# Stops inside a group's gathers, and an earlier store, in the first layer of a graph kernel

## The edit

GpSimd's gathers of a group, from group 5 on, are cut in two parts (13 and 12), and in the steps with visits in three (10, 8 and 7). Between parts GpSimd waits until TensorE has done stage 8 of the builds of the same step (in steps with visits stage 5, and then stage 10). The store of the counts waits for the last eviction alone, and no longer for the first sum of rows in the next step as well.

```diff
--- before.py
+++ after.py
@@ -251,6 +251,8 @@
 
             c0, c1 = PART[h]
             sp.dma_start(counts[:, k % 4, c0:c1, :].rearrange("p c s -> p (c s)"), group_counts(k, h)).then_inc(l_load[k % 4][h], 16)
+
+        MID, MID_V = ((13, 8),), ((10, 5), (18, 10))
 
         def layer_0():
 
@@ -752,9 +754,6 @@
                                     sp.dma_start(v_counts[:, i, :, :].rearrange("p c s -> p (c s)"), group_counts(v, 0)).then_inc(z_vload, 16)
                             if builds(g):
                                 sp.wait_ge(z_counts[BP - 1], g + 1)
-                                sp.sem_inc(s_mark, 1)
-
-                                sp.wait_ge(z_sum[0], g + 1)
                                 sp.dma_start(stash[g % 2][g // 2], stage[:, g % 2, :, :].rearrange("p c m -> p (c m)")).then_inc(z_stash[g % 2], 16)
                         turns(sp, step)
                         for k in range(2):
@@ -778,11 +777,18 @@
 
                                     gp.wait_ge(z_sum[1], g - 3)
                                     gp.sem_inc(s_mark, 1)
+                                j = 0
                                 if g >= 5:
 
                                     gp.wait_ge(z_agg, g - 1)
                                     gp.sem_inc(s_mark, 1)
-                                gathers(gp, 0, J, x[:, :], rows[:, slot, :, :], src_t[:, slot, :], z_rows[slot])
+                                    for until, stage_n in (MID_V if T_VISIT <= g < T_VISIT + NV // VG else MID):
+                                        gathers(gp, j, until, x[:, :], rows[:, slot, :, :], src_t[:, slot, :], z_rows[slot])
+                                        j = until
+
+                                        gp.wait_ge(z_built[stage_n], g + 1)
+                                        gp.sem_inc(s_mark, 1)
+                                gathers(gp, j, J, x[:, :], rows[:, slot, :, :], src_t[:, slot, :], z_rows[slot])
                         turns(gp, step)
 
                     @block.scalar
```

## The computation

```python
def _L0_gnn_ref(node_feat, edge_feat, eps, src, dst):
    m = relu(node_feat[src] + edge_feat)
    neigh = segment_sum(m, dst, num_segments=n)
    return (1.0 + eps[0]) * node_feat + neigh
def _L1_gnn_ref(node_f, src, dst):
    out_deg = clip(segment_sum(ones, src, n), 1.0)
    in_deg = clip(segment_sum(ones, dst, n), 1.0)
    x = node_f * rsqrt(out_deg)[:, None]
    agg = segment_sum(x[src], dst, n)
    return agg * rsqrt(in_deg)[:, None]
x = layernorm(x + _L0_gnn_ref(x, edge_attr_32, eps, src, dst))
x = layernorm(x + _L1_gnn_ref(x, src, dst))
```

## The kernel as it stood

| | before |
|---|---|
| median of 3 runs | 4686.88 us (4685.91 to 4687.83) |
| the profiled execution: its time, its span | 4686.45 us, 4684.6 us |
| busy, of the span: TensorE (PE) | 3124.0 us (67%) |
| busy: VectorE (DVE) | 2952.9 us (63%) |
| busy: ScalarE (ACT) | 2627.1 us (56%) |
| busy: GpSimd (POOL), and its idle time | 2995.0 us (64%); before gathers 1100.2 us, of which "issue" 936.5 us |
| one gather (L176): count, mean | 3125, 958 ns |
| sum of rows and edges (L516): idle before it for rows | 872.9 us |

### Its profile

One profiled execution on the slowest core, in us unless ns is written; L12 is line 12 of the kernel. 1 busy time (PEld: TensorE's weight loads), 2 busy tenths in 40 slices (PEclk: granted clock), 3 DMA queues, 4 the chain that ended last, 5 costly groups with the idle time before them and its releaser, 6 DMA issues. The chain is left out here.

```text
span 4684.6 us, 57763 instructions
## 1 busy us (share of the span) xinstructions
PE 3124.0 (67%) x21063; PEld 1744.3 (37%) x21063; DVE 2952.9 (63%) x4699; ACT 2627.1 (56%) x2951; POOL 2995.0 (64%) x3134
## 2 busy tenths in 40 slices
PE   1665556555655555555555677777777787669998
PEld 0222222222222222221112244444444444269997
DVE  6877777777777777765555555555555555554444
ACT  1866666666666666666666665666666666610000
POOL 7577777777777777777777766767676666700000
PEclk8666666666666666665555688888888888679998
DMA  2322323332323223332322455554555555267774
GB/s 64 102 92 92 98 81 99 99 99 83 97 92 98 85 95 98 99 93 94 98 91 81 157 192 183 180 203 169 200 176 195 181 181 202 69 195 239 240 240 171
DMA packets 222923, 632.86 MB, mean 135 GB/s; under 512 B 102523, under 2 KB 157493, under 8 KB 190261
## 3 DMA queue, kind: packets, MB, share of 16 engines
q1 hardware_dynamic: 122639, 577.75, 33.6%
q0 software_dynamic: 100000, 51.40, 6.7%
HBM read 368.92 MB, written 260.00 MB: 134 GB/s over the span
## 5 line engine op out<-in xcount | busy, mean ns | idle before, releaser
L176 POOL DMA_INDIRECT rows<-in_x,src_t x3125 | 2993.4, 958 | 1100.2 <-issue 936.5
L827 ACT ACTIVATE big<-built 128x1000 fp8e4<-128x1000 f32 x2000 | 2271.4, 1186 | 510.5 <-PE built L983 505.3
L983 PE MATMUL built<-key_hot,x_wide 100*128 100x500 bf16 x4000 | 1570.9, 498 | 1220.4 <-ACT big L827 1163.6
L156 DVE TENSOR_TENSOR key_hot<-iota_ps,hk_g 100x4000 bf16<-100x4000 f16 x500 | 1114.9, 2230 | 0.0
L983 PEld LDWEIGHTS built<-key_hot,x_wide 100*128 100x128 bf16 x4000 | 320.8, 110 | 2062.9 <-ACT big L827 1546.4
L516 DVE TENSOR_TENSOR sum_ps<-sum_ps,rows 128x416 f32<-128x416 f32 x250 | 145.7, 583 | 974.7 <-DMA rows<-in_x,src_t 872.9
L941 PE MATMUL wave_bank<-ids,x_wide 128*97 128x480 fp8e4 x2240 | 583.8, 406 | 210.7 <-DVE slots_v L603 210.7
L156 DVE TENSOR_TENSOR x_wide<-iota_ps,hk_g 100x1024 bf16<-100x1024 f16 x500 | 343.2, 686 | 214.5 <-PE built L983 199.8
L941 PEld LDWEIGHTS wave_bank<-ids,x_wide 128*97 128x97 bf16 x2240 | 307.3, 139 | 457.7 <-issue 306.0
L1288 PE MATMUL applied<-counts,x_wide 128*128 128x160 fp8e4 x5780 | 444.6, 233 | 26.2 <-issue 22.9
L156 DVE TENSOR_TENSOR x_wide<-iota_ps,ids 128x1664 bf16<-128x1664 f16 x500 | 423.8, 889 | 0.0
(11 more groups left out here) (169 smaller groups left out, 1370.5 us busy)
## 6 DMA issues: line engine op xcount, KB each, us to landing
stash<-big SPq DMA_DIRECT2D x125, 2000.0 KB
ids<-stash SPq DMA_DIRECT2D x120, 1120.0 KB, 8.3
counts<-stash SPq DMA_DIRECT2D x125, 880.0 KB, 4.7
rows<-in_x,src_t POOLq DMA_INDIRECT x3125
edge_t<-in_edge_attr SPq DMA_DIRECT2D x61, 800.0 KB
counts<-stash SPq DMA_DIRECT2D x5, 1120.0 KB, 7.3
table<-x_wide SPq DMA_DIRECT2D x24, 96.0 KB
big<-in_dst SPq DMA_DIRECT2D x1, 1562.5 KB
```

Of the source, the lines that this page charges most:

```text
L156: return ve.tensor_tensor(out.rearrange("p n (w t) -> p n w t", t=2), row[0:p, 0:w].rearrange("p (w t) -> p w t", t=2).unsqueeze(1).to_bro ...
L176: gp.indirect_dma_start(rows_d[:, j, :], None, nodes, bass.IndirectOffsetOnAxis(ap=src_d[:, j:j + 1].bitcast(U32), axis=0),).then_inc(s, 16)
L827: sc.activation(stage[:, g % 2, :, m0:m0 + 2 * SPAN].rearrange("p c (b d) -> p b c d", b=2), built[n % 2][:, :, 0:KEYS].rearrange("p b (c ...
L983: last = te.matmul(built[n % 2][:, b, 0:KEYS], b_hot[:, r, t, :], key_hot[:, r, t, :], start=True, stop=True)
```

## Forecast, written ahead of the run

The prediction took GpSimd's gathers and the landing of a group's last rows to set the first layer's pace, with the stops closing a loop: 4687 + 236 + 144 + 18 + 10 = 5095 us, range 4960 to 5200.

## Measured

New time over old: 1.071, so slower.

The kernel became slower: 5019.96 us (5016.46 to 5022.51, 8 runs) against 4686.96 us before, a ratio of 1.071 (95% interval 1.0699 to 1.0722), 333 us more. The profiled execution spans 5021.0 us, 336.4 us more than before.

What follows compares the result with a forecast made beforehand.

Steps and rivals of the forecast that it cites:

- the loop that the stops close: First layer: sum starts evictions and builds, GpSimd stops for their stage, then remaining gathers and landing lead to the next sum.
- the earlier store: Store moved from the sum to the end of evictions: off the chain, can only lengthen the last gathers' landing, 10 us.
- landing: Time until rows are there after a group's last gather: 5.2 us in early groups, 6 us with visits.
- Early groups: 59 groups: 15.3 us to stage 8, 14.7 for 12 gathers, 5.2 landing; 35.2 in place of 31.2 us, 236 us more.
- Groups with visits: 40 groups: 24.2 us to stage 10, 8.5 for seven gathers, 6 landing; 38.7 against 35.1 us, 144 us more.
- The 18 groups between: Groups with no such extra work before stage 8: priced by estimate at 1 us each, 18 us.
- The way to the other side: Landing backlog empties during the stop, flat groups stay near 31.2 us, visits lose 3.3 us wait: about 4580 us; faster 0.08.

## Review

### Why the prediction was right in its total and wrong in its parts

The forecast was 5095 us in a range of 4960 to 5200; the kernel took 5020 us. The direction was right, and so was the loop that the stops close. That the total came so near is luck in part: the stops were to cost 398 us and cost 176 alone, the earlier store was to cost 10 us and cost 157 on top of them. The two errors, 222 us too much and 147 us too little, mostly cancel, so that 333 of the 408 us of forecast loss came.

**The main cause.** A group's gathers are 25 times 1.25 us, back to back, and the next step's first sum waits for all of them. The change makes the second part of them wait for a stage of the builds, and the builds themselves hang on that sum. So sum, stage, remaining gathers, landing of the rows (from the end of a group's last gather to the next sum) and next sum become a loop that is longer than the 31.2 us of the gathers. With the stops alone (store as late as before) the kernel took 4862.85 us, 176 us more than before; with the early store and stops at the same places, but for stages that were long done, it took 4694.9 us, and with the early steps' stop moved from stage 8 to stage 10 an early step rose from 33.5 to 35.1 us. It is the time until GpSimd goes on after the stage that costs; a cut in the gathers at which nothing has to be waited for costs nothing. The remaining 157 us (5020.0 against 4862.9) are the earlier store, which costs 18 us without the stops; with them it goes out ahead of the last rows of the groups with visits.

**Early groups (steps 5 to 63): 236 us were forecast, 131 us came.** The mechanism held, the sizes in it did not. The forecast loop was 15.3 us from the sum to stage 8, 14.7 us for 12 gathers and 5.2 us of landing, 35.2 us. The step that failed is the landing. The forecast took the gather at 1538.87 in the trace before for the first of its group, because TensorE's sums are named as what released it, and so the gather before it for the last of its group, 5.2 us before the sum at 1543.80. But the idle time before that row is 0.30 us, like that of every gather beside it: the event fell into an ordinary gap. Counted off in 25s, the row is the 23rd of its group; a group starts 1.1 us before the sum, and its rows are there 1.4 us after the last gather. The true loop is 16.5 or 17.7 us to the end of the stop, 14.7 us for 12 gathers and 1.4 us: 32.6 and 33.9 us in turn.

The forecast also let GpSimd go on as soon as the stage was done, at 15.3 us. ScalarE, which waits for the same stage, begins on it 15.7 us after the sum; GpSimd comes 0.8 us behind it in one step and 2.05 us in the next, 1.4 us on average over steps 5 to 63. That is most of the 2.2 us by which such a step grew: without this delay the loop would be 15.7 + 14.7 + 1.4 = 31.8 us, 0.6 us over the gathers' 31.2 (an estimate from these times; no run took the delay away).

On what the record of a gather covers, the Trainium skill says in "Perfetto Trace Analysis", section "DMA Instruction — SWDGE (GPSIMD)", that its end is the last descriptor written and that the movement of the data is not in it. The trace agrees: in the quiet early steps the sum starts 1.4 us after the record of the last gather, and in the loaded steps with visits 6.3 us after it.

**Groups with visits (steps 82 to 121): 144 us were forecast, 205 us came.** The loop was forecast at 38.7 us (24.2 to stage 10, 8.5 for seven gathers, 6 of landing) and measured at 39.2. The base was mis-sized: 35.1 us was read from one step, where the mean of the 40 is 34.0 us. That the 38.7 us came so near is luck, because all of it was put down to the stops: with the stops alone the landing falls to 2.5 us and a step takes 35.3 us, 1.3 us more than before or 52 us in all. It is the earlier store that brings the landing back to 6.3 us.

**The store: forecast off the chain, 10 us.** This step failed: with the stops the store is on the chain, through the landing. The forecast had the direction (it can only lengthen the landing) but not the size. With the store late in the 40 steps with visits alone the kernel took 4872.8 us, so 147 us hang on those 40 stores. Held late, they let the rows land 2.5 us after the last gather; half of their bytes early make it 4.7 us and 4944.1 us in all, all of them 6.3 us. Two things meet: the stops push the last seven gathers to the end of the step, behind the loads of counts (3360 KB), and the earlier store puts 2000 KB more beside them. The DMA engines are 96% busy until the rows are there. Before the change the sum held the store back, and that wait had kept it out of the way.

A longer landing also weighs more with the stops. In a step with visits before the change, GpSimd began the next group's gathers 32.1 us after the sum, 25 gathers took 31.0 us, and a landing of 5.3 us led to the sum two steps on: 68.3 us for two steps, so a microsecond of landing costs half of one a step. With the early store and a stop in the other steps alone, this landing was 6.3 us and the step only 0.4 us longer than before. With the stops in these steps the loop closes in one step (24.4 to the end of the second stop, 8.4 for seven gathers, 6.4 of landing: 39.2 us), and the landing counts in full. (All are means of the traces.)

By the Trainium skill's page "DMA: Bandwidth & Descriptors", section "SWDGE vs HWDGE vs iDMA", transfers begun by GpSimd and by SyncE feed different internal queues of the same DMA engines, which take turns between them. The trace agrees so far that the rows come later the more bytes SyncE has in flight (2.5, 4.7 and 6.3 us); how the queues take turns no run here shows.

**The 18 groups between (steps 64 to 81): 18 us were forecast, 3 us came.** There stage 8 is mostly done before the 13th gather has ended, so the stop is not reached.

**The way to the other side.** The forecast's strongest rival took the landing for a backlog that empties during the stop, which would have given about 4580 us. With visits and a late store the landing does shrink (5.2 us before, 2.5 us with stops), but the stop costs more than it gives: 35.3 us against 34.0 us a step.

### What to carry to other kernels

A wait put into the stream of an engine without slack costs what it waits, the time to go on included, and where the awaited work hangs on that stream it closes a loop: add up the loop from one event to the same event a step later. A store that nobody waits for still shares the DMA engines with the transfer that everybody waits for; find the bytes that are in flight when the last rows are due. A releaser beside an idle time no longer than the usual gap is no wait; find the first instruction of a group by counting.

### What was not expected of the hardware

Nearly every gather took 0.94 us, with 0.30 us to the next one: the mean over the kernel is 958 ns before and after, and rows of 0.94 us stand beside DMA engines at 9% and at 96%. What changed was the landing, from 1.4 to 6.3 us. The exceptions after the change are 18 gathers of 1.1 to 6.4 us: 14 in the first 90 us and four between 2648 and 2743 us, each of which overlaps a TENSOR_TENSOR of VectorE on 128x1792 f32, as here:

```profile
2647.10 2.02 DVE L576 TENSOR_TENSOR ids<-ids,stat_a 128x1792 f32<-128x1792 f32 x1
2647.93 2.01 POOL L176 DMA_INDIRECT rows<-in_x,src_t  x1 [0.30 <-issue]
```

In every second early step GpSimd went on 1.3 us later after the same stage (17.74 in place of 16.46 us after the sum), while ScalarE began on that stage at 15.7 us in both. Those are the steps in which SyncE issues the loads of indices and edges. It is not the issuing itself that GpSimd waits out: with the stop moved to stage 10 the last of these loads was issued by 17.3 us after the sum, ScalarE began on the stage at 17.8 us, and GpSimd still came 2.04 us behind it (medians). What delays it stays open.
